# The last three states of a selective scan by channel chunk, with a split expert load

### Which function is being tuned?

```python
h = _layernorm(x)
# for each direction: u, z = split(h @ in_w.T); u = silu(conv(u)); dt, B, C from u
dA = exp(dt[:, :, None] * A)                       # per channel and state
hst = hst * dA + (dt * u)[:, :, None] * B[:, None, :]
y = einsum('bdn,bn->bd', hst, C)                   # sum over the 16 states
y = (y + u * D) * silu(z)
x = x + concat(fwd @ out_w.T, bwd @ out_w.T) @ proj_w.T + proj_b
# experts
d = softmax(logits, over tokens); c = softmax(logits, over slots)
hid = gelu(einsum('bnpd,ndh->bnph', xs, w1) + b1)
ys = einsum('bnph,nhd->bnpd', hid, w2) + b2
y = einsum('bnpd,bmnp->bmd', ys, c)
out = layernorm(h + y)
```

### What does the change do?

- The last three states (13, 14, 15) of the second direction are regrouped: unit 29 holds chunk 0 of all three, unit 30 chunk 1, unit 31 chunk 2. Their B rows are kept in SBUF in the place of the fourth flow tile, so the ring of flow tiles has three places from unit 24 on. Each chunk is gated for itself, the first ahead of the last scan; a third of the last product goes to GpSimd. Output products of the first direction all lie in the loop.
- The gated values are written over the gate and no longer over u; half of the second part of one slot (576 KB) is loaded in the loop instead of in the route stage.
- Route: the tokens' softmax comes ahead of the slots' softmax, one of two masks is applied on ScalarE, and TensorE does five transposes with no use at its end.

```diff
+FIRST_PART = W2_COLS // 2
+HOLD_LAID = 5
+WHOLE_UNITS = 2 * NS - CH
+LAST_STATES = (14, 15, 13)
+ROWS = ([("c", u) for u in range(27)] + [("b", 0), ("c", 27), ("b", 1), ("c", 28), ("b", 2)] + [("c", u) for u in range(29, 2 * NS)])
+SHORT_RING = 24
+OUTPUT_UNITS = tuple(range(NS + 2, 2 * NS - 2)) + (NS + 4, NS + 7, NS + 10, NS + 12)
...
+        def flow(u):
+            return mem.flow[u % FLOWS if u < SHORT_RING else (u - SHORT_RING) % (FLOWS - 1)]
...
                 sp.wait_ge(gated, 2)
                 load_w1(sp, mem, w, EARLY + MIDDLE, loaded)
+                sp.wait_ge(y_added, NS + 6)
+                load_w2_part(sp, mem, w, EARLY + MIDDLE, slice(0, FIRST_PART), loaded)
...
+                def add_chunk(u):
+                    c = u - WHOLE_UNITS
+                    if u < UNITS - 1:
+                        pe.wait_ge(z_made, u + 1)
+                    else:
+                        pe.wait_ge(gated, 2 + c)
+                    for k in range(CH):
+                        if u == UNITS - 1:
+                            if k == 0:
+                                pe.wait_ge(third_z_made, 1)
+                            else:
+                                pe.wait_ge(last_z_made, k)
+                        for a in range(2):
+                            low, high = max(c * T, a * HALF), min((c + 1) * T, (a + 1) * HALF)
+                            if low < high:
+                                at = k * T - c * T
+                                last = nc.tensor.matmul(...)   # ident x flow(u)[:, at+low:at+high]
+                    last.then_inc(y_whole, 1)
...
-                for u in range(UNITS):
-                    if u + 1 < UNITS:
+                for u in range(UNITS - 1):
+                    if u + 1 < WHOLE_UNITS:
                         spread_b(u + 1)
-                        spread_c(u + 1)
+                    if WHOLE_UNITS - 3 <= u < WHOLE_UNITS:
+                        spread_row("b", u - WHOLE_UNITS + 3)
+                    spread_row("c", u + 1)
...
-                    if u > 0:
+                    if u > WHOLE_UNITS:
+                        add_chunk(u - 1)
+                    elif u > 0:
                         add_y(u - 1)
...
-                    if NS + 1 < u < UNITS - 1:
-                        first_output(u - NS - 2)
-                add_y(UNITS - 1)
-                for k in range(NS - 3, (1 + CH) * NBLK):
-                    first_output(k)
-                for i in range(NBLK):
+                    for _ in range(OUTPUT_UNITS.count(u)):
+                        first_output(outputs)
+                        outputs += 1
+                for i in range(2):
+                    out_product(1, 0, i)
+                add_chunk(UNITS - 2)
+                for i in range(2, NBLK):
                     out_product(1, 0, i)
-                for i in range(NBLK):
-                    for c in range(1, CH):
+                add_chunk(UNITS - 1)
+                for c in range(1, CH):
+                    for i in range(NBLK):
                         step = out_product(1, c, i)
...
+                def keep_b(k):                       # ScalarE
+                    act.wait_ge(row_made, row_at("b", k) + 1)
+                    act.wait_ge(y_added, SHORT_RING - 1)
+                    nc.scalar.activation(chunk(mem.b_rows, k), bank(mem, C_BANK, T), ACT.Copy).then_inc(row_kept, 1)
...
+                    if u < WHOLE_UNITS:              # GpSimd, z(u)
+                        pool.wait_ge(row_kept, row_at("c", u) + 1)
+                        ...
+                    else:
+                        pool.wait_ge(row_kept, len(ROWS))
+                        nc.gpsimd.tensor_tensor(flow(u), flow(u), mem.c_rows, ALU.mult).then_inc(z_made, 1)
...
                 for u in range(UNITS):               # VectorE
                     state_in(u)
+                    if u == UNITS - 1:
+                        gate_chunk(0)
                     scan(u)
                     if u in (NS + 2, NS + 3):
-                        gate(0, u - NS - 2)
+                        gate(u - NS - 2)
+                gate_chunk(1)
                 ve.wait_ge(scanned, UNITS)
-                for c in range(CH):
-                    tile = chunk(mem.flow[(UNITS - 1) % FLOWS], c)
-                    nc.vector.tensor_tensor(tile, tile, mem.c_row[(UNITS - 1) % C_ROWS], ALU.mult).then_inc(last_z_made, 1)
-                for a in range(2):
-                    gate(1, a)
+                ve.wait_ge(row_kept, len(ROWS))
+                for k in range(1, CH):
+                    tile = chunk(flow(UNITS - 1), k)
+                    nc.vector.tensor_tensor(tile, tile, chunk(mem.c_rows, k), ALU.mult).then_inc(last_z_made, 1)
+                gate_chunk(2)
...
-                load_w2(sp, mem, w, EARLY + MIDDLE, loaded)       # route
+                load_w2_part(sp, mem, w, EARLY + MIDDLE, slice(FIRST_PART, W2_COLS), loaded)
...
+                nc.scalar.activation(mem.d_pair[:, :, :, 1, :], d_split, ACT.Copy, scale=mem.mask[:, 1:2]).then_inc(d_masked, 1)
...
+                hold_clock(nc, mem, 4, HOLD_LAID)
...
-        buffers["gated"] = buffers["u"]
+        buffers["gated"] = buffers["gate"]
```

More of the change, by code:

```diff
@@ L156, in load_w2, with load_w2_part @@
     engine.dma_start(mem.w2_slots[slot], w["experts"][pair][:, W1_COLS:]).then_inc(loaded.w2[slot], 16)
+def load_w2_part(engine, mem, w, pair, cols, loaded):
+    slot = pair % SLOTS
+    engine.dma_start(mem.w2_slots[slot][:, cols], w["experts"][pair][:, W1_COLS:][:, cols]).then_inc(loaded.w2[slot], 16)
 def load_pair(engine, mem, w, pair, loaded):
@@ L485, in mixer_stage @@
                 "split_chain exp one_made err less_error logged sized dt0_ready dt1_ready dtu0_ready dtu1_ready skip "
-                "b_made c_made c_kept decayed in_made scanned z_made last_z y_added y_whole zeroed gate1 gated out_made "
+                "b_made row_made row_kept decayed in_made scanned z_made last_z third_z y_added y_whole zeroed gate1 gated out_made "
                 "ve_chain rest").split()))
         UNITS = 2 * NS
+        assert [LAST_STATES.index(u % NS) for u in range(WHOLE_UNITS, UNITS)] == [u % C_ROWS for u in range(WHOLE_UNITS, UNITS)]
         def job(*what):
@@ L581, in spread_b, with spread_row @@
                                      start=True, stop=True).then_inc(b_made, 1)
[L583 to L589, removed]
+                def spread_row(kind, u):
+                    k = row_at(kind, u)
+                    if k >= 1:
+                        pe.wait_ge(row_kept, k)
+                    if kind == "c":
+                        d, col = u // NS, NS + u % NS
+                    else:
+                        d, col = 1, LAST_STATES[u]
+                    nc.tensor.matmul(bank(mem, C_BANK, T), mem.pick[:, col:col + 1].broadcast_to([SPLIT, 128]), mem.split[d],
+                                     start=True, stop=True).then_inc(row_made, 1)
                 def add_y(u):
                     d, n = divmod(u, NS)
-                    if u < UNITS - 1:
-                        pe.wait_ge(z_made, u + 1)
+                    pe.wait_ge(z_made, u + 1)
                     for a in range(2):
-                        if u == UNITS - 1:
-                            pe.wait_ge(last_z_made, CH - 1 + a)
-                        last = nc.tensor.matmul(bank(mem, Y_BANK[d] + a, HALF), mem.ident, half(mem.flow[u % FLOWS], a), start=n == 0, stop=n == NS - 1)
+                        last = nc.tensor.matmul(bank(mem, Y_BANK[d] + a, HALF), mem.ident, half(flow(u), a), start=n == 0, stop=n == NS - 1,
+                                                skip_group_check=True)
                         if n == NS - 1:
@@ L604, in add_y @@
                         last.then_inc(y_added, 1)
+                def add_chunk(u):
+                    c = u - WHOLE_UNITS
+                    if u < UNITS - 1:
+                        pe.wait_ge(z_made, u + 1)
+                    else:
[10 more added lines that the diff above has]
+                                at = k * T - c * T
+                                last = nc.tensor.matmul(bank(mem, Y_BANK[1] + a, high - low, 128, low - a * HALF), mem.ident,
+                                                        flow(u)[:, at + low:at + high], start=False, stop=c == a + 1 and k == CH - 1, skip_group_check=True)
+                    last.then_inc(y_whole, 1)
                 def add_skip(d, a):
                     pe.wait_ge(skip_ready, d * CH + CH - 1 + a)
-                    nc.tensor.matmul(bank(mem, Y_BANK[d] + a, HALF), mem.ident, half(mem.gated[d], a), start=False, stop=False)
+                    nc.tensor.matmul(bank(mem, Y_BANK[d] + a, HALF), mem.ident, half(mem.u[d], a), start=False, stop=False, skip_group_check=True)
                 def residual(i):
@@ L719, in skip @@
                     act.wait_ge((dtu0_ready, dtu1_ready)[d], 1)
-                    nc.scalar.activation(chunk(mem.gated[d], c), chunk(mem.u[d], c), ACT.Copy,
```

(62 more changed lines are left out.)

44 lines of the change are left out of this document (24 added, 20 removed).

### What did one profiled run look like?

One profiled execution on the slowest core, in us unless ns is written; L12 is line 12 of the kernel. 1 busy time (PEld: TensorE's weight loads), 2 busy tenths in 40 slices (PEclk: granted clock), 3 DMA queues, 4 the chain that ended last, 5 costly groups with the idle time before them and its releaser, 6 DMA issues. The chain is left out here.

```text
span 371.1 us, 6059 instructions; the slowest of 8 cores (365.7 to 371.1 us)
## 1 busy us (share of the span) xinstructions
PE 302.3 (81%) x2433; PEld 173.6 (47%) x2433; DVE 205.0 (55%) x321; ACT 119.2 (32%) x258; POOL 88.6 (24%) x71
## 2 busy tenths in 40 slices
PE   1899997956975868787789899999989849779993
PEld 1764475632432523343367444444544414747562
DVE  5999965899998879999958221112211211110113
ACT  1101153799885656775303210000010000000012
POOL 1000022016699995666602000000000000000000
PEclk9999998955999989999999899999999987998998
DMA  7999601999995080300007999999999999999970
GB/s 185 294 328 230 129 2 45 306 319 340 349 340 213 0 256 2 127 0 0 2 0 224 301 364 317 343 335 341 347 343 348 339 345 333 333 325 343 344 250 24
DMA packets 12180, 86.89 MB, mean 234 GB/s; under 512 B 1596, under 2 KB 2348, under 8 KB 3640
## 3 DMA queue, kind: packets, MB, share of 16 engines
q1 hardware_dynamic: 11996, 86.39, 71.4%
q10 hardware_dynamic: 156, 0.11, 0.1%
HBM read 86.27 MB, written 0.22 MB: 233 GB/s over the span
## 5 line engine op out<-in xcount | busy, mean ns | idle before, releaser
L600 PE MATMUL psum<-flow,ident 128*128 128x432 f32 x128 | 57.8, 577 | 16.1 <-POOL flow L843 15.6
L843 POOL TENSOR_TENSOR flow<-flow,c_row 128x864 f32<-128x864 f32 x31 | 62.4, 2017 | 31.8 <-DVE flow L965 31.3
L965 DVE TENSOR_TENSOR_SCAN flow<-decay,psum 128x864 f32<-128x864 f32 x32 | 62.5, 1953 | 1.1
L1387 DVE TENSOR_TENSOR share<-psum,owner 128x288 f32<-128x288 f32 x16 | 7.3, 457 | 77.6 <-PE psum L1290 77.6
L1341 ACT ACTIVATE ys<-psum 128x192 f32<-128x192 f32 x16 | 5.3, 330 | 139.6 <-PE psum L1282 139.6
L763 ACT ACTIVATE decay<-dt,a_neg 128x280 f32<-128x280 f32 x96 | 43.5, 518 | 16.7 <-DVE flow L965 12.0
L600 PEld LDWEIGHTS psum<-flow,ident 128*128 128x128 f32 x128 | 23.4, 201 | 37.2 <-POOL flow L843 22.1
L951 DVE TENSOR_TENSOR psum<-dtu,psum 128x864 f32<-128x864 f32 x32 | 34.0, 1062 | 6.9 <-PE psum L580 4.3
L1236 PE MATMUL psum<-early_slots,xs 128*16 128x384 f32 x252 | 32.7, 506 | 0.6 <-PEq L1042 0.6
L1369 DVE COPY rows<-psum 128x384 f32<-128x384 f32 x16 | 8.9, 558 | 40.5 <-PE psum L1236 40.5
L1282 PE MATMUL psum<-early_slots,rows 128*32 128x192 f32 x504 | 27.5, 345 | 3.9 <-DMA early_slots<-in_experts 3.9
(11 more groups left out here) (218 smaller groups left out, 397.1 us busy)
## 6 DMA issues: line engine op xcount, KB each, us to landing
early_slots<-in_experts SPq DMA_DIRECT2D x42, 1152.0 KB, 30.0
late_slots<-in_experts SPq DMA_DIRECT2D x12, 1152.0 KB, 22.1
middle_slot<-in_experts SPq DMA_DIRECT2D x6, 1152.0 KB, 29.6
early_slots<-in_x_rest SPq DMA_DIRECT2D x3, 1512.0 KB, 19.7
w_slot<-in_experts SPq DMA_DIRECT2D x2, 1152.0 KB, 36.1
late_slots<-in_experts SPq DMA_DIRECT2D x2, 768.0 KB, 34.9
early_slots<-in_x_rest SPq DMA_DIRECT2D x2, 756.0 KB, 19.7
pack<-in_pack SPq DMA_DIRECT2D x1, 1201.5 KB
```

What stands on the lines that cost most here:

```text
L600: last = nc.tensor.matmul(bank(mem, Y_BANK[d] + a, HALF), mem.ident, half(mem.flow[u % FLOWS], a), start=n == 0, stop=n == NS - 1)
L843: nc.gpsimd.tensor_tensor(chunks(mem.flow[u % FLOWS]), chunks(mem.flow[u % FLOWS]), mem.c_row[u % C_ROWS].unsqueeze(1).broadcast_to([128, ...
L965: nc.vector.tensor_tensor_scan(tile[:, order], mem.decay[u % DECAYS][:, order], in_psum()[:, order], 0.0, ALU.mult, ALU.add).then_inc(scan ...
```

### How long did it take before?

| | |
|---|---|
| median of 3 runs | 374.16 us (371.57 to 374.87) |
| the profiled execution | 372.91 us, span 371.1 us |
| spans of the cores | 365.7 to 371.1 us |
| TensorE busy | 302.3 us (81%) |
| VectorE busy | 205.0 us (55%) |
| ScalarE, GpSimd busy | 119.2 us, 88.6 us |
| HBM read | 86.27 MB |

### What was expected?

The stream of expert weights was taken to set the end. Half load 1.7 us plus earlier mixer end 0.9 us gave 2.6 us, from 374.2 to 371.5 us, 8 in 10 between 368.8 and 374.0.

### What happened to the run time?

The edit cost 0.81% of the run time.

The changed kernel takes 376.29 us (median of 10 runs) against 373.18 us before (10 runs): 1.0081 times as long, 95% interval 1.0058 to 1.0104. The forecast was 371.5 us, faster. The profiled execution took 376.93 us, its slowest core 375.1 us.

The account below looks back on a forecast made before the run.

Parts of the forecast that it names:

- Both terms of the forecast's sum: 1.7 us from loading half a slot's second part in the idle loop, plus 0.9 us from an earlier mixer end.
- the half load: In the loop over the states: 576 KB (0.59 MB) of weights loaded there wins 1.7 us at 341 GB/s.
- the route stage, said to bring nothing: Behind the mixer: a shorter route stage, mask on ScalarE and idle transposes run beside a busy stream, bringing nothing.
- a stall of about 1.4 us: At the first chunk's gate, ahead of the last scan: its late data stall VectorE about 1.4 us; mixer net 0.9 to 1.1.
- the gate and the stall: Ahead of the last scan on VectorE: first chunk's gate adds 0.45 us, waiting for its late data about 1.4 us.
- The tail: Behind the last scan: shorter last addition, gate and only about eight output products (2.7 us) save 2.9 us.
- The rival named for the other side: Last eight loop units 0.6 us longer each, first gate stalls longer, about 377 us; slower by over 1% given 0.08.

### Why was the prediction wrong?

The forecast was 2.6 us faster; the kernel became 3.1 us slower (373.18 to 376.29 us, ratio 1.0081, interval 1.0058 to 1.0104).

**The main cause** is the last C row of the mixer, which comes too late. The chunked units need the C rows of all three last states at once. TensorE spread the last of them behind a row addition that itself waits for GpSimd, so GpSimd waited 2.8 us for it before its first chunked product. TensorE stood idle for 2.6 us waiting for that product, its granted clock fell to about half on seven of eight cores, and the chunk addition behind it took up to 3.25 us in place of 1.72. VectorE then stood 2.4 us at the first chunk's gate, ahead of the last scan. The step to the last scan took 7.3 us in place of 3.2. With that row alone spread one unit earlier, the changed kernel took 371.3 us, 0.9934 (0.9904 to 0.9964) of the kernel before. From 1.0081 to 0.9934 it is 5.5 us, more than the whole loss, and they hang on that one instruction's place.

The parts, in us, medians of eight cores in one profiled execution each (the loop from its first to its last scan; the mixer's tail behind it; the route stage up to the load that waits for TensorE to free the first expert slot):

| | loop | tail | route | ratio |
|---|---|---|---|---|
| before | 104.2 | 8.2 | 17.5 | 1 |
| changed | 106.1 | 6.1 | 19.4 | 1.0081 |
| changed, TensorE kept busy in its wait | 104.6 | 6.1 | 17.9 | 1.0002 |
| changed, last C row one unit earlier | 102.9 | 6.3 | 16.5 | 0.9934 |

Both terms of the forecast's sum failed, and so did one that it had put at nothing: the mixer was to win 0.9 to 1.1 us and won 0.2 (112.4 to 112.2 us), the half load was to win 1.7 us and won nothing, and the route stage, said to bring nothing, became 1.9 us longer and cost that, since the load that refills the stream waits for its end. The first scan also started 1.7 us later, which stays unexplained: it did so too in a kernel in which nothing ahead of it differs from the kernel before.

**The first step that failed** was "I work that out as a stall of about 1.4 us. Net 0.9 to 1.1 us." for the mixer. The mechanism was named rightly: the late row, the chain through the 1.72 us addition and the 2.0 us product. Its size was not: the last step grew by 4.1 us where the gate and the stall were to add 1.9 (0.45 + 1.4). Two things were missed in it.

- GpSimd and VectorE hold each other up. The multiplication in the chunked units reads two tiles in SBUF where the earlier ones read one in SBUF and one in PSUM. When VectorE starts it first, by 0.05 us, GpSimd's product takes 2.89 us and not 2.02. When GpSimd starts first, VectorE's takes 2.49 us and not 1.07. The Trainium skill, "SBUF — State Buffer", section "Who interferes with whom", says that a VectorE instruction with two SBUF inputs contends with a GpSimd instruction that reads SBUF, that the port pair they share is an exclusive lock, and that the order of issue decides who blocks. The trace agrees: VectorE's instruction of 183.09 us lost 1.4 us, and GpSimd's 2.0 us product, begun at 182.65, still had 1.6 us to run. No run takes this cost out by itself.
- The clock. TensorE's wait was counted as time only. It also cost the full clock (2.4 to 1.2 GHz, granted 0.51 from 186 to 188 us). With 20 transposes of no use in that wait, and GpSimd as late as ever, the clock stayed at 1.00 there and the ratio fell from 1.0081 to 1.0002, 3.0 of the 5.5 us; the last step fell from 7.3 to 5.8 us. The other 2.5 us went only with the row's place.

**What lies behind the mixer** was taken as covered: "a shorter route stage, the mask on ScalarE and the idle transposes run beside a busy stream and should bring nothing". The stream was not busy all that time, and the stage became longer. At its end TensorE's clock fell before too, but on six of eight cores (two before) it now stayed down for the longer time, which came to 3.4 us of clock lost in place of 1.7. The load that waits for the first experts came 19.4 us behind the mixer on those six and 16.5 us on the two cores with no fall. With the row spread early there was no fall there on six cores, and the load came at 16.5 us in the median; with TensorE kept busy in the mixer there was a fall on seven, on three of them the long one. The granted clock of all runs (median over cores and runs) bears this out beyond the profiled executions: 0.941 in the changed kernel, 0.948 before, 0.950 with TensorE kept busy, 0.951 with the row early. Why the place of a row in the mixer decides over the clock 20 us later stays open. It is not simply the fall in the mixer that carries on: the core that had none there had the long one here, and the two with the longest there had none.

In the changed kernel the old arrangement of the route stage gave 376.8 us, ratio 1.0055 (1.0032 to 1.0078), which overlaps the changed kernel's interval; the long fall was there on all eight cores. Whether the idle transposes at the stage's end help to keep the clock once the mixer is mended stays open too; the old route stage was not tried with the early row.

**The half load** in the idle loop was taken as a gain of 1.7 us at the end, on the reading that the stream of weights has no slack. It has none while it flows, but its length in the queue is bounded by the slots. 0.59 MB less in the queue behind the mixer means that the stream is through sooner with what it may load, and stands until TensorE frees the first slot. Alone on the kernel before it gave a ratio of 1.0017 (0.9991 to 1.0044), with 1.2 us more of gaps; taken back from the changed kernel it left the ratio at 1.0068 (1.0046 to 1.0090), while the gaps fell from 2.9 to 1.3 us. The step failed: a prefetch into a full ring moved bytes here, not the end.

**The tail** was forecast 2.9 us shorter and became 2.1 us shorter (8.2 to 6.1 us). The whole gain is in the products behind the last addition (5.04 to 2.76 us). That addition was to shrink from 1.72 to about 0.6 us and still took 1.72, so the first of these products started 2.65 us behind the last scan (core 4), and not earlier than before (2.47 us, core 2).

**A gain was missed.** The change also waits for VectorE's own last scan first and for the B row second, where it was the other way round. That alone, on the kernel before, shortened the gap ahead of each multiplication from 0.11 to 0.04 us, the loop by 2.2 us, and gave a ratio of 0.9969 (0.9955 to 0.9983). In the changed kernel the steps up to the last are shorter by the same 0.07 us, which hides half of the longer last step; without it the change would most likely have been slower still, but that was not run.

With the row early, the ratio of 0.9934 comes near the 0.993 that was forecast. That is luck. The loop is 1.3 us shorter there only because the order of the waits saves 2.2 us, and the route stage is 1.0 us shorter; neither was in the sum, which held 1.7 us for the half load instead. (The sum also has a slip: 374.2 - 2.6 is 371.6 and not 371.5.)

The rival named for the other side (each of eight units 0.6 us longer, a longer stall at the first gate, the mixer's end 5 us later, 377 us) came near the measured time. Its longer stall was there, 2.4 us; but the steps up to the last became shorter, 3.1 us, and the mixer took no longer as a whole.

### What carries over to other kernels?

When units of a pipeline are regrouped so that one needs several earlier small results at once, look at where the last of those results stands in its engine's order, and what it stands behind; a 0.3 us instruction in the wrong place cost about 5 us here. Price an idle hole of TensorE twice, once as a wait and once as slower matmuls behind it: here a hole of 2.6 us was followed by an addition of 3.25 in place of 1.72 us. A stage that runs beside a busy stream costs nothing only as long as it does not itself free what the stream waits for. Before pricing a prefetch by bytes over bandwidth, ask what releases the next load once the ring is full; and in a tight loop, try the wait that is satisfied last first and the one that is long satisfied behind it (0.3% here).

### What did the runs show of the hardware that was not expected?

- Behind a hole of 2.6 us in TensorE's work the granted clock fell to about half on seven of eight cores and stayed at 1.00 on the eighth, at the same place of the same program; so the same change cost cores differently (last step 7.3 or 5.7 us). With 20 transposes of no use in the hole it stayed at 1.00 on all eight. The Trainium skill, "TensorE: Matmul & The Clock Gate", section "What's actually happening", names the same two levels, 1.2 and 2.4 GHz; the windows show them as 0.50 and 1.00.
- The order of two waits on VectorE was worth 0.07 us for each instruction, 2 us over the loop, though the B row was there 0.4 us or more ahead in 28 of 32 units (kernel before, cores 0, 2 and 4).
- VectorE's multiplication with both inputs in SBUF took 1.07 or 2.49 us, and GpSimd's product 2.02 or 2.89 us, depending on which of the two had started first.
